# Moving a norm, a relu, a rounding and two layer-norm ends off VectorE in a Mamba + FFN kernel

## What was changed

- VectorE loses: the norm of dt (`dtn`, now a ScalarE Copy with a scale), the relu and the rounding of the turns (now one GpSimd operation of 1024 columns each), and the ends of both layer norms (`x1`, `ot`, now GpSimd). Four `hid` copies become one operation of 512 columns. The hidden values are kept in turns (weights scaled in the setup), so GpSimd's `zt` operations go.
- ScalarE's three pairs of Ln and Exp for inverse roots become one pair a tile on five columns (`rstds`).
- The conv bias moves into the silu. The decay buffer grows from 8 to 12 steps, and `exponents`, `rates`, `decays` get irregular places; other places in TensorE's, ScalarE's and VectorE's lists move. Three more steps of 16 are done in halves.

```diff
-LEAD = 6
+DSTEPS = 12
-WHOLE = (0, 1, 2, 4, 6, 7, 8, 9, 10, 13, 14)
+WHOLE = (1, 2, 3, 4, 9, 12, 13, 14)
...
 # TensorE
+                    if t == 1 and j.on(-2):
+                        pe.wait_ge(s_x1, j.count(-2))
+                        pe.wait_ge(s_xTe, min_tile(j, 6, 1))
+                        for k in range(MH):
+                            last = T.transpose(G2[:, P * k:P * (k + 1)], x1[:, P * k:P * (k + 1)], ident)
+                        last.then_inc(s_x1T, 1)
...
-                    if t == 15 and j.on(-1):
-                        pe.wait_ge(s_x1, j.count(-1))
...
 # ScalarE
+            def rstds(j, k):
...
+                act.wait_ge(s_b1, clipped(j, k - 1))
+                act.wait_ge(s_b2, clipped(j, k - 4))
+                act.wait_ge(s_red, clipped(j, k + 3))
...
+                S.activation(rstd[:, :], var[:, 1:10:2], ACT.Ln, bias=eps[:, :]).then_inc(s_lv, 1)
+                act.wait_ge(s_lv, rounds(j, k))
+                S.activation(rstd[:, :], rstd[:, :], ACT.Exp, scale=-0.5).then_inc(s_rstd, 1)
...
+                    if t == 0 and j.on(0):
+                        rates(j, 0, 8)
+                    if t == 2 and j.on(0):
+                        rates(j, 0, 10)
+                    if t == 3 and j.on(0):
+                        rates(j, 0, 12)
+                    if t == 5 and j.on(0):
+                        rates(j, 0, 14)
+                    if t == 10 and j.on(1):
+                        rates(j, 1, 0)
+                    if t == 11 and j.on(1):
+                        rates(j, 1, 2)
+                    if t == 13 and j.on(1):
+                        rates(j, 1, 4)
+                    if t == 14 and j.on(1):
+                        rates(j, 1, 6)
...
+                    if t == 14:
+                        rstds(j, 0)
+                    if t == 15 and j.on(3):
+                        act.wait_ge(s_rstd, rounds(j, 0))
+                        act.wait_ge(s_fs, j.count(2))
+                        S.activation(dtn[:, :], xd[:, 0:R], ACT.Copy, scale=rstd[:, 4:5]).then_inc(s_dtn, 1)
...
 # VectorE
-                if t == 4 and j.on(-4):
-                    dve.wait_ge(s_n2, j.count(-4))
...
-                    V.tensor_scalar(ot[:, slot, :], r2[:, :], st2[:, 6:7], st2[:, 8:9], SUB, MUL).then_inc(s_ln2, 1)
-                    V.tensor_scalar(kf[:, 0:MF // 2, :], kf[:, 0:MF // 2, :], 0.0, None, MAX)
-                    V.tensor_scalar(kr[:, 0:MF // 2, :], zt[:, 0:MF // 2, :], ROUND, ROUND, ADD, SUB)
-                    V.tensor_scalar(x1[:, :], r1[:, :], st1[:, 6:7], st1[:, 8:9], SUB, MUL).then_inc(s_x1, 1)
-                    V.tensor_scalar(kf[:, MF // 2:, :], kf[:, MF // 2:, :], 0.0, None, MAX).then_inc(s_act, 1)
-                    V.tensor_scalar(kr[:, MF // 2:, :], zt[:, MF // 2:, :], ROUND, ROUND, ADD, SUB).then_inc(s_k, 1)
-                    V.tensor_scalar(dtn[:, :], xd[:, 0:R], rs[:, 2:3], None, MUL)
...
+                if t == 14 and j.on(-1):
+                    moments(st1, 0, s_q1, s_b1, j.count(-1))
+                if t == 15 and j.on(3):
+                    dve.wait_ge(s_rstd, rounds(j, 0))
+                    normed(j, lc, R + N, 3, maskC).then_inc(s_l, 1)
...
                 if t == 14 and j.on(3):
-                    dve.wait_ge(s_rs, j.count(3))
+                    dve.wait_ge(s_rstd, rounds(j, 0))
...
+                    normed(j, lb, R, 2, maskB)
...
 # GpSimd
-                last = G.tensor_scalar(zt[:, m, :], hid[:, j.slot(k, 2), m, :], 0.1 * INV_2PI, turn0[:, m:m + 1], MUL, ADD)
+                    G.tensor_scalar(flat(kf[:, :, :]), flat(kf[:, :, :]), 0.0, 1.0, MAX, MUL).then_inc(s_act, 1)
+                    G.tensor_scalar(flat(kr[:, :, :]), flat(hid[:, j.slot(-2, 2), :, :]), ROUND, ROUND, ADD, SUB).then_inc(s_k, 1)
+                    G.tensor_scalar(x1[:, :], r1[:, :], var[:, 0:1], rstd[:, 0:1], SUB, MUL).then_inc(s_x1, 1)
+                    G.tensor_scalar(ot[:, slot, :], r2[:, slot, :], var[:, 2:3], rstd[:, 1:2], SUB, MUL).then_inc(s_ln2, 1)
```

More of the change, by code:

```diff
@@ L290, in body @@
                                           parts[:, i, q, :]).then_inc(m_pw, 16)
+                if j.on(-4):
+                    sp_.wait_ge(s_ln2, j.count(-4))
+                    slot = j.slot(-4, 2)
+                    for g in range(4):
+                        sp_.dma_start(out_t[bass.ds(j.tile(-4), 1), :, g, :, :].rearrange("n h b c -> (n h) b c"),
+                                      ot[32 * g:32 * (g + 1), slot, :]).then_inc(m_out[slot], 16)
             iterations(sp_, body)
@@ L388, in body @@
                         c_products(j, 0, 0)
-                    if t == 6 and j.on(2):
+                    if t == 5 and j.on(-2):
+                        pe.wait_ge(s_x1Te, j.count(-2))
+                        pe.wait_ge(s_r2, j.count(-4))
+                        up(G1[:, 0:2 * P], wf1, 0, 0, 2, x1T)
+                    if t == 6 and j.on(-2):
+                        up(G1[:, 2 * P:4 * P], wf1, 0, 2, 4, x1T).then_inc(s_hm, 1)
+                    if t == 7 and j.on(2):
                         pe.wait_ge(s_dt, j.count(2))
@@ L394, in body @@
                         last.then_inc(s_uT, 1)
-                    if t == 6 and j.on(-1):
+                    if t == 7 and j.on(0):
+                        for m in range(MI):
+                            T.matmul(Y[:, P * m:P * (m + 1)],
+                                     u[:, j.slot(0, RING), m, :], diagD[:, m, :], start=False, stop=False)
+                    if t == 8 and j.on(0):
+                        pe.wait_ge(s_cbp, j.count(0))
+                        T.matmul(Y[:, :], cbp[:, :], xt[:, j.slot(0, RING), :], start=False, stop=False).then_inc(s_cbm, 1)
+                    if t == 8 and j.on(-1):
                         pe.wait_ge(s_v, j.count(-1))
@@ L400, in body @@
                         last.then_inc(s_vT, 1)
[L401 to L411, removed]
+                    if t == 9 and j.on(0):
+                        c_products(j, 0, 1)
+                    if t == 9 and j.on(-2):
+                        pe.wait_ge(s_hidA, j.count(-2))
+                        up(G1[:, 0:2 * P], wf1, 0, 4, 6, x1T)
+                    if t == 10 and j.on(-2):
+                        up(G1[:, 2 * P:4 * P], wf1, 0, 6, 8, x1T).then_inc(s_hm, 1)
+                    if t == 10 and j.on(3):
                         pe.wait_ge(s_u, j.count(3))
@@ L417, in body @@
                         last.then_inc(s_xd, 1)
[L418 to L441, removed]
+                    if t == 10 and j.on(-1):
+                        pe.wait_ge(s_vTe, j.count(-1))
+                        out_proj(j, -1, (0, 1))
+                    if t == 11 and j.on(-1):
+                        out_proj(j, -1, (2, 3))
                     if t == 12 and j.on(1):
@@ L448, in body @@
                         last.then_inc(s_xkT, 1)
[L449 to L455, removed]
-                        c_products(j, 0, 2)
+                    if t == 12 and j.on(6):
+                        pe.wait_ge(s_xTe, j.count(6))
+                        pe.wait_ge(s_hidB, j.count(-2))
+                        up(G1[:, 0:2 * P], win, 0, 0, 2, xT)
+                    if t == 13 and j.on(6):
+                        up(G1[:, 2 * P:4 * P], win, 0, 2, 4, xT).then_inc(s_hs, 1)
+                    if t == 13 and j.on(0):
+                        c_products(j, 0, 2)
+                    if t == 14 and j.on(7):
+                        pe.wait_ge(s_r1, j.count(-1))
+                        slot = j.slot(7, 2)
+                        pe.wait_ge(m_xn[slot], j.uses(7, 2) * (16 * 4))
+                        for k in range(MH):
+                            last = T.transpose(G2[:, P * k:P * (k + 1)], xn[:, slot, P * k:P * (k + 1)], ident)
+                        last.then_inc(s_xT, 1)
                     if t == 15 and j.on(3):
                         pe.wait_ge(s_l, j.count(3))
+                        pe.wait_ge(s_dtn, j.count(3))
                         pe.wait_ge(s_xkTe, min_tile(j, 1, 1))
@@ L462, in body @@
                         T.matmul(G0[:, 384:384 + TS], lb[:, :], steps[:, :], start=True, stop=True).then_inc(s_fs, 1)
-                    if t == 15 and j.on(-1):
-                        pe.wait_ge(s_x1, j.count(-1))
[L465 to L468, removed]
+                    if t == 15 and j.on(-3):
+                        pe.wait_ge(s_act, j.count(-3))
+                        pe.wait_ge(s_hidB, min_tile(j, -2, 1))
+                        pe.wait_ge(s_hse, min_tile(j, 6, 1))
+                        pe.wait_ge(s_r2, j.count(-4))
+                        ffn_down(j, -3, (0, 1))
+                    if t == 15 and j.on(-3):
+                        ffn_down(j, -3, (2,))
             iterations(pe, body)
@@ new lines, in silus_and_sine @@
+            def silus_and_sine(j, k):
+                if j.on(k):
+                    act.wait_ge(s_gate, j.count(k))
+                    act.wait_ge(s_v, j.count(k - 1))
```

(151 more changed lines are left out.)

320 lines of the change are left out of this document (124 added, 196 removed).

## What the kernel has to compute

```python
proj = x @ in_proj_w.T                     # x: (8, 1024, 256); I = 512
hs, gate = proj[..., :I], proj[..., I:]
u = silu(conv4(hs) + conv_b)               # causal-like window of 4 along time
x_dbl = u @ x_proj_w.T                     # 64 + 16 + 16 columns
dt = rmsnorm(x_dbl[..., :64], dt_ln_w); Bm = rmsnorm(x_dbl[..., 64:80], b_ln_w); Cm = rmsnorm(x_dbl[..., 80:], c_ln_w)
dt = softplus(dt @ dt_proj_w.T + dt_proj_b)
h = exp(dt * A) * h + dt * u * Bm          # one step per time index, 1024 steps, state (8, 512, 16)
y = (einsum(h, Cm) + u * D) * silu(gate)
x1 = layernorm(x + y @ out_proj_w.T)
hidden = x1 @ W1 + b1                      # 1024 columns
q = hidden + quantum_phase * w_imag * sin(theta + 0.1 * hidden) * 0.1
out = layernorm(x1 + relu(q) @ W2 + b2)
```

## Where the time went without the edit

| | before |
|---|---|
| time, median of 3 runs | 2575.54 us (2575.37 to 2577.64) |
| profiled execution, its time and its span | 2576.03 us, span 2574.2 us |
| VectorE (DVE) busy | 2198.1 us, 85% |
| TensorE (PE) busy | 2041.9 us, 79% |
| ScalarE (ACT) busy | 1849.5 us, 72% |
| GpSimd (POOL) busy | 1748.5 us, 68% |
| GpSimd, the 512 `zt` operations of line 828 | 192.1 us, 375 ns each |
| GpSimd, a tensor_scalar of 128x512 (line 839) | 670 ns each |
| VectorE, the 256 `hid` copies of line 790 | 71.5 us |
| ScalarE, one `rates` and one `decays` of a pair of steps | 1019 ns, 1062 ns |
| granted TensorE clock | 0.971 of full |

### One profiled run, no edit

One profiled execution on the slowest core, in us unless ns is written; L12 is line 12 of the kernel. 1 busy time (PEld: TensorE's weight loads), 2 busy tenths in 40 slices (PEclk: granted clock), 3 DMA queues, 4 the chain that ended last, 5 costly groups with the idle time before them and its releaser, 6 DMA issues.

```text
span 2574.2 us, 40549 instructions
## 1 busy us (share of the span) xinstructions
PE 2041.9 (79%) x11396; PEld 1245.3 (48%) x11396; DVE 2198.1 (85%) x4590; ACT 1849.5 (72%) x3061; POOL 1748.5 (68%) x2822
## 2 busy tenths in 40 slices
PE   1578888888888878888888887888888888887785
PEld 1334455455545545544554554555455455444444
DVE  2288998999899899989988999999998999899993
ACT  1577778777777777877777777787777778777772
POOL 0945776777677677767767767776776776777444
PEclk9689999999999999999999999999999999999997
DMA  4321332332232133223223213322322332332210
GB/s 102 60 56 36 62 56 44 56 60 46 50 62 56 38 62 59 43 54 61 54 42 62 56 41 59 60 46 50 62 53 42 62 57 43 56 56 48 42 30 9
DMA packets 96302, 134.52 MB, mean 52 GB/s; under 512 B 16781, under 2 KB 92301, under 8 KB 92622
## 3 DMA queue, kind: packets, MB, share of 16 engines
q1 hardware_dynamic: 96078, 131.93, 26.8%
HBM read 71.59 MB, written 58.72 MB: 51 GB/s over the span
## 4 chain that ended last, share of the span: by engine, by line
DVE 32%; ACT 28%; issue 21%; PE 13%; POOL 1%; DVEq 1%; DMA 0%; ACTq 0%; POOLq 0%; SPq 0%
DVE X L698 12%; DVE ah L693 11%; ACT dA L496 6%; ACT dA L503 5%; PE X L320 3%; PE G L337 3%; ACT L479 3%; ACT L537 3%; PE E L313 2%; PE Y L329 2%; ACT hid L597 2%; ACT kf L548 2%; DVE lb L785 2%; ACT u L542 2%; ACT ll L557 1%
## 5 line engine op out<-in xcount | busy, mean ns | idle before, releaser
L496 ACT ACTIVATE dA<-E 128x1024 f32<-128x1024 f32 x512 | 521.9, 1019 | 576.5 <-PE E L313 575.8
L698 DVE SCALAR_TENSOR_TENSOR X<-X,bs,ah 128x512 f32<-128x512 f32 (+1 forms) x1344 | 809.6, 624 | 47.8 <-PE X L320 4.5
L693 DVE TENSOR_TENSOR ah<-X,dA 128x512 f32<-128x512 f32 (+1 forms) x1344 | 725.5, 559 | 102.4 <-PE Y L329 24.0
L320 PE MATMUL X<-rw,selX 96*128 96x512 bf16 x1024 | 403.3, 394 | 390.5 <-DVE ah L693 384.6
L503 ACT ACTIVATE dA<-dA 128x1024 f32<-128x1024 f32 x512 | 543.8, 1062 | 9.1
L320 PEld LDWEIGHTS X<-rw,selX 96*128 96x128 bf16 x1024 | 101.4, 99 | 783.9 <-DVE ah L693 724.8
L890 POOL TENSOR_TENSOR cu<-cv 128x512 f32<-128x512 f32 x64 | 81.2, 1269 | 435.6 <-ACT u L542 435.0
L313 PE MATMUL E<-rw,selE 96*128 96x512 bf16 x1024 | 314.1, 389 | 5.6 <-DMA rw<-row_store 2.8
L828 POOL TENSOR_SCALAR zt<-hid,turn 128x128 f32<-128x128 f32 x512 | 192.1, 375 | 154.0 <-ACT hid L597 116.7
L337 PEld LDWEIGHTS G<-x1T,wf 128*128 128x128 f32 x2048 | 272.5, 194 | 37.0 <-issue 10.6
L345 PE MATMUL G<-wf,kf 128*128 128x256 f32 x1024 | 262.9, 391 | 22.0 <-DVE kf L773 17.3
(11 more groups left out here) (142 smaller groups left out, 3618.9 us busy)
## 6 DMA issues: line engine op xcount, KB each, us to landing
row_store<-parts SPq DMA_DIRECT2D x384, 128.0 KB, 2.3
rw<-row_store SPq DMA_DIRECT2D x192, 256.0 KB, 6.5
xn<-in_x SPq DMA_DIRECT2D x256, 32.0 KB
xk<-in_x SPq DMA_DIRECT2D x256, 32.0 KB
out<-ot SPq DMA_DIRECT2D x256, 32.0 KB
wf<-in_w SPq DMA_DIRECT2D x2, 1024.0 KB
rw<-a_parts SPq DMA_DIRECT2D x6, 256.0 KB, 9.6
win<-in_w_in SPq DMA_DIRECT2D x1, 1024.0 KB
```

The source lines that it names most:

```text
L320: T.matmul(X[t % 2][:, :], selX[0:ROWS, :], rw[0:ROWS, j.slot(k, 2), strip(t), :], start=True, stop=True).then_inc(s_xb, 1)
L496: S.activation(flat(dA[:, t % ASTEPS:t % ASTEPS + 2, :]), E[:, :], ACT.Exp).then_inc(s_p1, 1)
L693: V.tensor_tensor(ah[:, t % ASTEPS, c], X[(t - 1) % 2][:, c], dA[:, t % ASTEPS, c], MUL).then_inc(s_ah, n)
L698: V.scalar_tensor_tensor(X[t % 2][:, c], X[t % 2][:, c], bs[:, j.slot(0, RING), t:t + 1], ah[:, t % ASTEPS, c], MUL, ADD).then_inc(s_h, n)
```

## Measured

Run time went up by 8.6%.

The changed kernel takes 2796.88 us (median of 4 runs, 2793.14 to 2803.21) against 2576.06 us of the kernel before in the same comparison: ratio 1.0857, 95% interval 1.0844 to 1.0870. It is 221 us slower. The mean granted TensorE clock fell from 0.97 to 0.88.

What follows compares the result with a forecast made beforehand. VectorE, busy 85% of the span, was taken as the bound. Taking off 338.8 us busy, 98.7 us idle and perhaps 28 us of copies turned 2575 into about 2110 us; 140 given back made 2250 us, between 2140 and 2390.

Steps and rivals of the forecast that it cites:

- VectorE loses about 5.3 us of work a tile: VectorE's list: seven groups leave it, 338.8 us busy and 98.7 us idle in front of them; hid copies save perhaps 28 more.
- part of the moved VectorE operations was waiting inside the instruction: VectorE's moved operations: the 64-column norm of dt takes 1535 ns, a 512-column relu 1090 or 451, partly waiting on another engine.
- such waiting goes with the instruction: VectorE's moved operations: the waiting inside them, while another engine works, leaves VectorE together with them; no separate size given.
- GpSimd's load hardly changes: GpSimd's list: 3 us of turns a tile go, new operations of about 3.5 us come, priced by a 670 ns 512-column one.
- x1 so late that TensorE waits for it: TensorE at step 1: x1 from GpSimd, behind splits and rounding, holds up the scan 8 us a tile: about 2620 us; slower 0.08.
- 140 us would be given back: Whole tile: about 2.2 us a tile returned for gap-filling operations, halved steps, root waits and little room on other engines.
- VectorE would wait for the joint inverse roots: VectorE after step 14: waits for the roots, behind ScalarE's four rates and decays from step 10; no separate size given.

## Review

### Why the prediction was wrong

Forecast were 2250 us (2140 to 2390), faster at 0.90; measured were 2797 us, 8.6% slower. The main cause of the slowdown is GpSimd's load, which the prediction took as hardly changed and which rose from 27.3 to 36.6 us a tile. A second step, the relief that was expected from VectorE, was mis-sized too: with GpSimd's load back at 27.3 us a tile (its five slow groups of operations made fast by other arithmetic of the same size) the kernel took 2520 us, still above the 2390.

- **That VectorE loses about 5.3 us of work a tile** (338.8 us over 64 tiles) was right; that the time falls with it, since VectorE bounds the kernel, was right only in small part. The steady part of the trace, in the kernel before and in the one with GpSimd's operations made fast (length, busy time and instructions of PE, PEld, DVE, ACT, POOL, granted clock, DMA share, GB/s):

```profile
400.00:2300.00 1900.00, 1579.12 (x8972) 968.31 (x8970) 1720.09 (x3575) 1433.31 (x2396) 1376.50 (x2215) 0.99 0.28 53
```

```profile
400.00:2300.00 1900.00, 1659.96 (x9176) 1011.47 (x9175) 1480.70 (x3461) 1441.61 (x2296) 1412.24 (x2076) 0.95 0.29 55
```

  That is 50.4 tiles before and 52 after. VectorE's work fell from 34.1 to 28.5 us a tile, by 5.6, but the tile only from 37.7 to 36.5, by 1.2. The rest became idle time of VectorE, 3.6 us a tile before and 8.1 after.

- **That part of the moved VectorE operations was waiting inside the instruction** while another engine works was right, and the trace of the kernel before shows it. The norm of dt and GpSimd's tensor_tensor beside it (start, length):

```profile
1205.99 1.70 DVE L781 TENSOR_SCALAR dtn<-xd,rs 128x64 f32<-128x64 f32 x1
```

```profile
1205.22 2.42 POOL L861 TENSOR_TENSOR zt<-zt,kr 128x1024 f32<-128x1024 f32 x1
```

  In 56 of 64 tiles it starts inside this tensor_tensor and ends 0.05 to 0.06 us after it. That such waiting goes with the instruction held only in part: other VectorE operations came to meet GpSimd's. One of 128 columns with two inputs in memory took 336 ns in one run and 1854 ns in another, where it ended 0.15 us after the GpSimd tensor_tensor in which it had started. The Trainium skill, GPSIMD Engine Reference, Specifications, says that GpSimd's memory interfaces are shared with VectorE and contended by VectorE instructions with two such inputs; this operation agrees.
- **That GpSimd's load hardly changes** (the turns go, and the new operations come at "about 3.5 us by the 670 ns of a 512-column one") is the step that failed, and the main cause of the outcome. The 670 ns belong to multiply-multiply, and no tensor_scalar of GpSimd in the kernel before has another pair than multiply-multiply or multiply-add. The moved operations are max-multiply, add-subtract and subtract-multiply. The change also turned the scaled sine from multiply-multiply into multiply-subtract, a term that the prediction does not have. Measured alone at 512 columns with VectorE idle, multiply-multiply takes 0.60 us and multiply-add 0.76, these others 1.91 to 2.07. So relu, rounding, x1 and ot cost 3.64 + 3.64 + 1.23 + 1.22 = 9.7 us a tile and not 3.5, and the scaled sine 8 x 0.43 = 3.4 us more than before. With 3.0 us of turns gone, and 0.8 us less for the convolution and the splits, that is the 9.3 us a tile by which GpSimd's busy time rose. With multiply-multiply or multiply-add in all five groups, same places and sizes (relu, rounding and the subtraction of means left out), the kernel took 2520 us, 277 us less, and was 2.2% faster than before. With multiply-add in the scaled sine alone, which computes the same, it took 2589 us, 208 us less. The Trainium skill, GPSIMD Engine Reference, section 4.1, Engine selection, has one-input elementwise work at roughly line rate on GpSimd; here that can hold for two of six pairs at most, and the measurement decides.
- **The way to the other side, x1 so late that TensorE waits for it**, was named (at 2620 us) and came: loops of 41.8 us in the median from x1 to x1, with TensorE standing 2.0 us in the mean and up to 4.6 us ahead of x1's transposes. It was given too little weight, since the price of GpSimd's work was wrong. With x1 moved ahead of the rounding the kernel took 2593 us, and GpSimd, 90% busy, hardly ever waited. The late x1 also cost TensorE's clock: after the idle time the granted clock was 0.50 (1.2 of 2.4 GHz) where the gate product of the loop runs. Each half of it took 1.91 us in the median, and 1.02 us at full clock in the run with x1 moved ahead. From x1's transposes to the end of the gate product TensorE took 7.1 us in the mean, against 4.9 us in that run. The prediction has no such term.
- **That 140 us would be given back** (of a time of 2110 us, had all of VectorE's relief come off the end) is the second step that failed: with GpSimd's operations made fast it is 410, from 2110 to 2520 us. That VectorE would wait for the joint inverse roots was named and came, with 2.7 us a tile; 2.8 us a tile for the squares came beside it. Moving the roots ahead of rates that wait for TensorE cut their wait from 139 to 43 us of 1900 and gave 32 us. Moving three ScalarE operations out of the way cost 34 us, and with the squares moved as well 19 us. As one wait went, others came, VectorE's meetings with GpSimd and TensorE's waits among them. TensorE is busy 1660 of 1900 us there, 31.9 us a tile of 36.5, and has the largest share of the chain of waits, 38%. That its in-order list sets the rest of the pace fits these runs, but no run made TensorE faster, so this part is argued and stays open.

### What to carry to other kernels

Price an operation on the engine it moves to by a row of that engine with the same operations, not only the same size and kind: on GpSimd the pair of operations changed a tensor_scalar about threefold. Where no row has them, as here, the price is unknown and a few such operations behind the kernel's last work measure it. Before moving work off the bottleneck, write down the receiving engine's load a tile and follow who waits for its last product; where the loop through it becomes longer than the tile, the relief shows up only as idle time on the old bottleneck. A rewrite that keeps the mathematics (adding a negated offset in place of subtracting) was worth 208 us, more than the 178 us that the operations themselves became shorter, since they were on the loop.

### What the runs showed of the hardware

- GpSimd's tensor_scalar at 512 columns: 0.60 us (multiply, multiply), 0.76 (multiply, add), 2.07 (multiply, subtract and subtract, multiply), 1.91 (max, multiply and add, subtract). A tensor_tensor of 512 columns takes 1.27 to 1.28 us, so the slow pairs with one input are slower than an operation with two.
- A VectorE operation that starts inside a GpSimd tensor_tensor can wait it out. A 128-column one of 336 ns took 1854 ns, and ended 0.15 us after the tensor_tensor in 55 of 64 tiles; a 64-column one with one input took 1.69 us and ended 0.05 us after it in 56 of 64. Moving work between engines' lists changes who meets whom, and that gave back 96 us in one run.
- TensorE's wait for a late x1 cost more than itself in this kernel: the granted clock was 0.50 in the work behind it, and half a gate product took 1.91 us; with x1 on time it took 1.02.
